# Four graph layers: two PSUM banks for the last graphs of layer 3, the last norms in pairs, and new orders on all engines

## The edit

For graphs from `LATE` on, layer 3 takes turns on two banks, so that a transpose waits for the dot product two graphs back. From `OWN_V3` on, the values of layer 3 go to two further banks in turns. For the last four graphs the power and the bias columns are made for two graphs at a time. The last graph is normalised on VectorE and stored by itself. On TensorE the values of layer 2 (`V2`) stand ahead of `DOT3`; on the other engines most blocks are the old cycle begun at another point, with some moved by a few places, and the preparation of weights stands at other steps.

```diff
-FIRST, LAST = HEAD - 1, G + OUT + 3
+FIRST, LAST = HEAD - 2, G + OUT + 2
...
+LATE = G - 9
+OWN_V3 = G - 6
...
+def l3_waits(g):
+
+    return g if g < LATE else g - 1
+
+
+def norms_at(s):
+
+    k = G + STAT3 - 1 - s
+    return () if k in (1, 3) else (col(s) - 1, col(s)) if k in (0, 2) else (col(s),)
...
+        def l3(g):
+            return b_xw0 if g >= LATE and (g - LATE) % 2 == 0 else b_l3
+
+        def v3(g):
+            return b_gate[:, D:2 * D] if g < OWN_V3 else (b_mix if g % 2 else b_y1)[:, 0:D]
...
-            sp.wait_ge(stored, 16 * (G // 2))
+            sp.wait_ge(out_done, G - 1)
+            sp.dma_start(out[G - 2], x[:, G - 2, :]).then_inc(stored, 16)
+            sp.wait_ge(last_done, 1)
+            sp.dma_start(out[G - 1], x[:, G - 1, :]).then_inc(stored, 16)
+            sp.wait_ge(stored, 16 * (G // 2 + 1))
...
@@ gpsimd @@
+                if 0 <= s - 1 < G + STAT3 and norms_at(s - 1):
+
+                    t = col(s - 1)
+                    wait(pool, veps0_done, s)
+                    wait(pool, veps_done, s - RES1, G + STAT3 - RES1)
+                    if len(norms_at(s - 1)) == 1:
+                        gp.tensor_tensor(rstd[:, 1:5, t], veps[:, 1:5, t], minus_half[:], ALU.pow).then_inc(rstd_done, 1)
+                    else:
+
+                        gp.tensor_tensor(rstd[:, 3, t - 1:t + 1], veps[:, 3, t - 1:t + 1], minus_half[:, 0:2], ALU.pow)\
+                            .then_inc(rstd_done, 2)
...
@@ vector @@
+                if at(s, OUT) == G - 1:
+
+                    t = col(G - 1 + STAT[3])
+                    dve.wait_ge(nb3_done, G)
+                    v.tensor_scalar(x[:, G - 1, :], x[:, G - 1, :], rstd[:, ROW[3], t:t + 1], nb[:, 0, t:t + 1],
+                                    ALU.mult, ALU.add).then_inc(last_done, 1)
...
@@ tensor @@
+                if (g := at(s - 1, V2)) is not None:
+                    wait(pe, res_done[2], g)
+                    wait(pe, res_done[3], s - 1 - GATE3 + 1, OWN_V3)
+                    times_x(b_gate[:, 0:D], lambda h, c: xt2[:, g % XT2, 2 * h + c, :], w2, D, 2 * D)\
+                        .then_inc(v_done[2], 1)
                 if (g := at(s, DOT3)) is not None:
                     pe.wait_ge(k_lo, g + 1)
-                    split_product(b_l3[:, 2 * ATT:3 * ATT], lambda h: a16[:, g % NA, h, :], lambda h: k16[:, g % 2, h, :],
+                    split_product(l3(g)[:, 2 * ATT:3 * ATT], lambda h: a16[:, g % NA, h, :], lambda h: k16[:, g % 2, h, :],
                                   True).then_inc(ak_done, 1)
...
+                if (g := at(s, TURN3)) is not None:
+                    pe.wait_ge(res_done[2], g + 1)
+                    wait(pe, dot_done[3], l3_waits(g))
+                    if g == LATE:
+                        pe.wait_ge(s0_done, G)
...
+                if (g := at(s, GATE3)) is not None:
+                    if g < OWN_V3:
+                        wait(pe, res_done[2], s - GATE2)
+                        wait(pe, res_done[3], g)
+                    else:
+
+                        pe.wait_ge(h1_done, G)
+                        pe.wait_ge(lk_done, G)
+                        pe.wait_ge(res_done[3], g - 1)
+                    times_x(v3(g), lambda h, c: xt3[:, g % XT3, 2 * h + c, :], w3, P, P + D)\
+                        .then_inc(v_done[3], 1)
...
```

More of the change, by code:

```diff
@@ L62 @@
 HI1A = 1
[L63 to L66, removed]
+HI2 = 4
+HI3 = 4
+MEAN_V2 = 3
+M2 = 4
 MEAN3 = 3
 SCORES = 1
-LO1B = 1
+LO1B = 0
 LO1A = 2
-BIAS = 3
+BIAS = 1
 SUM_QK2 = 2
 CENTRE_V2 = 3
-LO2 = 5
-CENTRE3 = 4
-LO3 = 9
+LO2 = 4
+CENTRE3 = 3
+LO3 = 10
 XTF = 4 * QUAD
@@ L379, in _ @@
             for s in range(FIRST, LAST):
-                if (g := at(s, OUT)) is not None and g % 2:
+                if (g := at(s, OUT)) is not None and g % 2 and g < G - 1:
                     sp.wait_ge(out_done, g + 1)
@@ L437, in _ @@
                     gp.tensor_tensor(x[:, g, :], x[:, g, :], s0[:, g % 2, 0:D], ALU.add).then_inc(res_done[0], 1)
-                if 0 <= s - 3 < G + STAT3:
-                    t = col(s - 3)
+                if (g := at(s - 3, STAT3)) is not None and norms_at(s - 3):
                     pool.wait_ge(rstd_done, s - 2)
-                    for n in (1, 0):
-                        gp.tensor_scalar(nb[:, n, t:t + 1], mv[:, 3 + n, t, 0:1], rstd[:, 3 + n, t:t + 1], -1.0,
-                                         ALU.mult, ALU.mult).then_inc(nb_done, 1)
+                    for t in norms_at(s - 3):
+                        gp.tensor_scalar(nb[:, 0, t:t + 1], mv[:, 3, t, 0:1], rstd[:, 3, t:t + 1], -1.0,
+                                         ALU.mult, ALU.mult).then_inc(nb3_done, 1)
+                if (g := at(s, MIX1)) is not None:
+                    r = g % 2
+                    pool.wait_ge(ex_done, g + 1)
+                    wait(pool, ty_done, g - 1)
+                    gp.tensor_tensor(alpha[:, r, :], adj[:, g, :], ex[:, r, :], ALU.mult).then_inc(alpha_done, 1)
                 if s == CENTRE_QK2:
@@ L465, in _ @@
             for s in range(FIRST, LAST):
[L466 to L473, removed]
+                if s == HI3:
+                    act.wait_ge(w3_centred, 2)
+                    sc.activation(w3[0][:], w3_f, ACT.Copy, scale=SCALE).then_inc(w3_hi, 1)
+                if (g := at(s - 1, L0)) is not None:
+                    act.wait_ge(h0_done, g + 1)
+                    sc.activation(s0[:, g % 2, 0:D], s0[:, g % 2, 0:D], ACT.Relu).then_inc(relu0_done, 1)
                 if (k := set_at(s - 1)) is not None:
@@ L478, in _ @@
                                   accum_out=psums[:, k, :]).then_inc(pexp_done, 1)
[L479 to L485, removed]
                 if (g := at(s - 1, L2)) is not None:
@@ L510, in _ @@
                     sc.activation(nat2[:, g % NAT2, 0, :], x[:, g, :], ACT.Copy).then_inc(hi2_done, 1)
+                if (g := at(s, NORM0)) is not None:
+                    t = col(g + STAT[0])
+                    act.wait_ge(nb0_done, g + 1)
+                    sc.activation(x[:, g, :], x[:, g, :], ACT.Identity, bias=nb[:, 1, t:t + 1],
+                                  scale=rstd[:, ROW[0], t:t + 1]).then_inc(norm0_done, 1)
                 if (g := at(s, L0)) is not None:
@@ L529, in _ @@
                     sc.activation(s1[:, g % 2, 0:D], s1[:, g % 2, 0:D], ACT.Relu).then_inc(relu1_done, 1)
[L530 to L536, removed]
+                if s == HEAD:
+                    for c in range(C):
+                        act.wait_ge(w0_loaded[c], 16)
+                        sc.activation(w0[0][:, c, :], w0_f[:, c, :], ACT.Copy, scale=SCALE).then_inc(w0_ready, 1)
                 if (g := at(s, L1)) is not None:
@@ L548, in _ @@
                         .then_inc(s0_done, 1)
+                if s == HI2:
+                    act.wait_ge(m2_done, 1)
+                    sc.activation(w2_f[:, :, 0:D], b_l2[:].rearrange("p (c e) -> p c e", c=C), ACT.Copy)\
+                        .then_inc(w2_hi, 1)
+                    act.wait_ge(w2_hi, 1)
+                    act.wait_ge(wv2_centred, 2)
+                    sc.activation(w2[0][:], w2_f, ACT.Copy, scale=SCALE).then_inc(w2_hi, 1)
+                if (g := at(s - 1, OUT)) is not None and g < G - 1:
+                    t = col(g + STAT[3])
+                    act.wait_ge(nb3_done, g + 1)
+                    sc.activation(x[:, g, :], x[:, g, :], ACT.Identity, bias=nb[:, 0, t:t + 1],
+                                  scale=rstd[:, ROW[3], t:t + 1]).then_inc(out_done, 1)
                 if (g := at(s, HEAD)) is not None and g % 2 == 0:
@@ L562, in _ @@
                         .then_inc(xt2_done, 1)
-                if (g := at(s + 1, HEAD)) is not None and g % 2 == 0:
+                if s == HI1B:
+                    act.wait_ge(w1b_loaded, 16)
+                    sc.activation(w1[0][:, :, 2 * D:3 * D], w1b_f, ACT.Copy, scale=SCALE).then_inc(w1b_hi, 1)
+                if (g := at(s + 2, HEAD)) is not None and g % 2 == 0:
                     if g == 2:
@@ L577, in _ @@
                     wait(act, dot_done[3], g - 1)
-                    sc.activation(qk[:, g % 2, :], b_l3[:, 0:2 * ATT], ACT.Copy,
+                    sc.activation(qk[:, g % 2, :], l3(g)[:, 0:2 * ATT], ACT.Copy,
                                   scale=rstd[:, ROW[2], t:t + 1]).then_inc(qk_saved, 1)
[L580 to L587, removed]
+                if (g := at(s + 1, MIX1)) is not None:
+                    act.wait_ge(xwa_done, g + 1)
+                    wait(act, res_done[1], g - 1)
+                    sc.activation(s1[:, g % 2, :], b_xw1[:], ACT.Copy, scale=1.0 / SCALE).then_inc(s1_done, 1)
+                    act.wait_ge(spread_done, g + 1)
+                    sc.activation(lk[:, g % 2, :], b_y1[:, D + 2:D + 2 + P], ACT.Prelu, bias=sj[:, g % 2, :],
+                                  alpha=SLOPE).then_inc(lk_done, 1)
+                if (g := at(s, L2)) is not None:
+                    act.wait_ge(ms2_done, g + 1)
```

(180 more changed lines are left out.)

253 lines of the change are left out of this document (60 added, 193 removed).

## What the kernel has to compute

```python
# layer 0
agg = (adj @ x) / max(rowsum(adj), 1e-6)
x = norm(x + relu(concat(x, agg) @ W.T))
# layer 1: transition T from exp(leaky_relu(sj + si)) * A, normalised by row
H = x @ Wk[0] + (T @ x) @ Wk[1] + (T @ T @ x) @ Wk[2] + biases
x = norm(x + relu(H))
# layer 2
w = softmax over nodes of sum_d(q * (adj @ k));   x = norm(x + w * (x @ Wv))
# layer 3, q and k of 64 features
w = softmax over nodes of sum_m((q @ k.T) * adj); x = norm(x + w * (x @ W_v.T))
```

## Where the time went without the edit

| | before |
|---|---|
| median of 3 runs | 557.85 us (556.61 to 558.07) |
| the profiled execution, its own time | 556.51 us |
| its span | 554.6 us |
| TensorE matmul busy | 536.1 us (97%) |
| VectorE busy | 485.3 us (88%) |
| ScalarE busy | 435.5 us (79%) |
| GpSimd busy | 342.9 us (62%) |
| mean granted clock of TensorE | 0.989 |

### One profiled run, no edit

How to read it: one execution, slowest core, us unless ns; L and a number is a source line. 1 busy time by engine, 2 the same in 40 slices (tenths; PEclk the granted TensorE clock), 3 DMA queues, 4 the chain that set the end, 5 groups by cost and what they waited for, 6 DMA issues and landing times. The chain is left out here.

```text
span 554.6 us, 15210 instructions
## 1 busy us (share of the span) xinstructions
PE 536.1 (97%) x4309; PEld 394.0 (71%) x4309; DVE 485.3 (88%) x2348; ACT 435.5 (79%) x1228; POOL 342.9 (62%) x570
## 2 busy tenths in 40 slices
PE   8999999999999999999999999999999999999972
PEld 3556777777777777777777777777777777777651
DVE  5888988998898899889889988898998889888984
ACT  5588887777787888788788888888888888787745
POOL 2677776656565656656565665656565665666645
PEclk9899999999999999999999999999999999999996
DMA  8623020020002121021212102121210000000013
GB/s 326 258 92 95 4 97 1 14 84 2 2 1 78 58 78 35 25 79 59 77 59 71 51 16 78 59 77 59 77 29 36 16 22 20 22 21 21 20 41 132
DMA packets 17416, 33.13 MB, mean 60 GB/s; under 512 B 1715, under 2 KB 10166, under 8 KB 17334
## 3 DMA queue, kind: packets, MB, share of 16 engines
q1 hardware_dynamic: 17046, 31.63, 17.4%
q10 hardware_dynamic: 288, 0.52, 0.3%
HBM read 23.76 MB, written 8.39 MB: 58 GB/s over the span
## 5 line engine op out<-in xcount | busy, mean ns | idle before, releaser
L844 PE MATMUL bank<-w_hi,xt 128*128 128x256 f16 (+3 forms) x1792 | 391.1, 296 | 3.2 <-DVE x L621 1.6
L844 PE MATMUL bank<-w_lo,xt 128*128 128x256 f16 (+3 forms) x896 | 262.1, 296 | 0.0
L844 PEld LDWEIGHTS bank<-w_hi,xt 128*128 128x128 f16 x1792 | 172.6, 99 | 69.6 <-issue 3.7
L422 POOL TENSOR_TENSOR rstd<-veps,minus_half 128x4 f32<-128x4 f32 x78 | 92.6, 1187 | 88.5 <-DVE veps L756 78.3
L437 POOL TENSOR_TENSOR x<-x,s 128x256 f32<-128x256 f32 x64 | 53.3, 833 | 108.8 <-ACT s L481 108.8
L844 PEld LDWEIGHTS bank<-w_lo,xt 128*128 128x128 f16 x896 | 87.7, 98 | 26.9 <-issue 0.3
L607 DVE BATCH_NORM_STATS2 bst<-x 128x6 f32<-128x256 f32 x256 | 101.1, 410 | 1.5 <-POOL x L437 1.1
L621 DVE SCALAR_TENSOR_TENSOR x<-bank,pcol,x 128x256 f32<-128x256 f32 x128 | 60.8, 479 | 1.0 <-PE bank L844 0.9
L469 ACT ACTIVATE s<-bank 128x512 f32<-128x512 f32 x64 | 38.2, 597 | 24.4 <-PE bank L844 20.1
L542 ACT ACTIVATE y<-bank 128x256 f32<-128x256 f32 x64 | 24.6, 384 | 37.9 <-PE bank L844 37.8
L431 POOL TENSOR_TENSOR s<-s,bias 128x256 f32<-128x256 f32 x64 | 46.7, 729 | 0.0
(11 more groups left out here) (123 smaller groups left out, 1160.9 us busy)
## 6 DMA issues: line engine op xcount, KB each, us to landing
x<-in_x SPq DMA_DIRECT2D x16, 512.0 KB, 4.8
out_x<-x SPq DMA_DIRECT2D x32, 256.0 KB, 2.3
xt_f<-in_x_t SPq DMA_DIRECT2D x15, 512.0 KB, 4.4
adj<-in_adj_t SPq DMA_DIRECT2D x16, 256.0 KB, 4.4
x<-in_w ACTq DMA_DIRECT2D x2, 256.0 KB, 4.4
xt_f<-in_x_t SPq DMA_DIRECT2D x2, 256.0 KB, 4.4
adj<-in_w1a SPq DMA_DIRECT2D x1, 512.0 KB, 6.1
adj<-in_wqk SPq DMA_DIRECT2D x1, 512.0 KB, 8.3
```

What stands on the lines that cost most here:

```text
L422: gp.tensor_tensor(rstd[:, 1:5, t], veps[:, 1:5, t], minus_half[:], ALU.pow).then_inc(rstd_done, 1)
L844: m = mm(dst, left(a), right(b), start=first and n == 0, stop=last and n == 2, skip_group_check=True)
```

## Timing with the edit

The kernel now needs 0.62% less time.

| | before | after |
|---|---|---|
| median of the runs | 557.85 us (556.61 to 558.07) | 554.02 us (553.82 to 554.17) |
| the profiled execution, its own time | 556.51 us | 554.02 us |
| its span | 554.6 us | 551.7 us |
| TensorE matmul busy | 536.1 us | 535.3 us |
| VectorE busy | 485.3 us | 491.0 us |

The ratio is 0.9938 with a 95% interval of 0.9924 to 0.9953: the kernel is 3.8 us faster by the medians. The two profiled spans differ by 2.9 us, the profiled executions' own times by 2.5 us. The 0.4 us between those two lies outside the span: the time is 1.9 to 2.0 us longer than the span in all executions of the kernel before, and 2.3 to 2.4 us longer in all those of the kernel after. What separates 2.5 us from 3.8 us is the scatter of the kernel before, 1.5 to 2 us; on the two chips of the experiments its medians were 556.77 and 556.63 us, over 20 and 23 runs.

The account below looks back on a forecast made before the run. TensorE was taken to bound the steady stretch, and the chain through VectorE the end. The terms 1.5 + 1.6 + 1.3 + 0.3 = 4.7 us led from 557.85 to 553.2 us, range 550.8 to 556.3 us.

Parts of the forecast that it names:

- The middle: Steady stretch, TensorE matmuls busy 120.00 of 120 us: no column taken away, orders nearly the old cycle, so nothing expected.
- First term: Drain, between q, k and adj times k: layer 2 values fill TensorE's 3.8 us wait, next transpose freed; 1.5 us.
- The bound by VectorE: Drain: VectorE, busy 8.84 of 10 us, leaves only about an eighth of such a stretch to win.
- Second term: End of the drain: last values ready beforehand in banks of their own, last addition follows at once; 1.6 us.
- Third term: Last two graphs: one power operation for both takes away 1.0 us, bias work between about 0.3 us.
- fourth: Very end: last norm of 0.60 us on VectorE and the smaller store give perhaps 0.3 us.
- The filling stretch: Start of the kernel, rearranged too: priced at zero, with 1.5 us either way.
- The way to a slower kernel: Middle: late operands stall TensorE 0.1 us for each of 64 graphs, 6.4 us, giving 559.6 us; slower by over 0.3%: 0.06.

## Looking back

### Why the prediction was nearly right

The main cause of the measured 3.8 us is the drain of the last graphs, from about 494 us on, where TensorE has gaps and VectorE answers them; the middle gave nothing. In the two traces the drain is 3.34 us shorter and the stretch before it 0.44 us longer. Three parts of it are nearly alike: layer 3's chain (1.30 us), the last values and statistics (0.88 us) and the last norms (1.16 us). The first takes two edits together: the values of layer 2 ahead of adj times k, and a second bank. From a landmark at 494 us, the second product of layer 1 of graph 59, to adj times k of graph 62 the old orders took 44.29 us with one bank and 44.28 us with two, so the bank by itself gives nothing there. The new orders took 46.24 us with one and 43.47 us with two. That is 0.82 of the 1.30 us; the other 0.48 us lies between adj times k of graphs 62 and 63, where the place of the values plays no part: 3.48 us before, 3.22 us with the banks put alone into the old kernel, 3.00 us after.

**The middle gives nothing.** The prediction put it at zero. Right: 306.28 us for the same stretch in both traces, with matmuls busy 120.00 of 120 us.

**First term: the wait for k and the next transpose, 1.5 us.** Right in size, which is in part luck: the stretch to the last adj times k is 1.30 us shorter. The prediction took the two edits, the values of layer 2 ahead of adj times k and the second bank, as two helps to the same gap and missed that the first loses without the second. With two banks, putting the values of layer 2 back behind adj times k cost 1.0 us (555.01 us against 554.02 us; 0.96 us in the traces from the landmark at 494 us to adj times k of graph 62); the wait for k rose from 1.8 to 4.1 us. With one bank the new place cost 0.7 us (558.62 against 557.89 us, on two chips and with executions that scatter by 2 us; 0.67 us in the traces over the same stretch): the values no longer stand between adj times k and the next transpose, and cover nothing of the dot product, so that the waits for it are 2.4 us in place of 1.1 us; and they wait themselves for VectorE's additions, 0.7 us in two waits. The whole change with one bank for layer 3 took 558.62 us, slower than the kernel before. The bound by VectorE, by which the term was sized, agrees with the trace: it is busy 9.57 of 10 us there now, up from 8.84.

**Second term: the last values ready beforehand, 1.6 us.** Right in mechanism, too large in size. The last addition follows the one before it in 1.12 us instead of 2.11 us, and adj times k to the last addition is 1.13 us shorter. But the last graph's statistics now follow later, since those of the graph before stand ahead of them, and 0.25 us come back before the last variance, so 0.9 us are left. The product's 1.45 us, on which the term rested, was at half clock. In a run of the kernel after with one bank for layer 3's values and full clock the distance was 1.48 us, so that the bank was worth 0.36 us. By the medians that kernel took 555.06 us, 1.0 us over the kernel after; the difference of the two readings is open. So part of the 0.99 us that the distance shrank is the clock's, which the prediction did not see in its 1.45 us.

**Third term: one power for two graphs, 1.3 us, and fourth, the last norm and store, 0.3 us.** Of the 1.6 us forecast the two give 1.16 us in the traces: the last variance to the end of the last norm took 3.25 us and takes 2.09 us. The power was mis-sized: taken back alone, single powers cost 0.68 us in the trace and 0.5 us by the medians (554.53 us), since a power for the graph before can begin while the last graph's statistics are taken. The kernel before already shows it:

```profile
548.18 1.02 POOL L422 TENSOR_TENSOR rstd<-veps,minus_half 128x4 f32<-128x4 f32 x1 [0.38 <-DVE veps L719]
548.77 0.17 DVE L719 SCALAR_TENSOR_TENSOR veps<-veps,mv 128x3 f32<-128x3 f32 x1
```

The first of the two powers starts 0.59 us ahead of the last variance, so taking it away could not give its whole 1.02 us. The norm itself takes 0.41 us on VectorE for 0.60 us on ScalarE. The smaller store gave nothing: from norm to end it is 2.58 us in both. Outside the span the new kernels even lose about 0.4 us: the time is 1.9 to 2.0 us over the span in all executions of the two kernels with the old orders and the old store, and 2.1 to 2.4 us in all of those with the new. Which edit does that was not tried.

**The filling stretch at zero, with 1.5 us either way.** It is 0.44 us longer, all of it before 65 us. About 0.3 us of that is the new orders': from 28 to 65 us seven kernels with them take 36.96 to 36.98 us, two without them 36.67 and 36.71 us. The rest is within the scatter of the first 28 us. Which of the moved blocks does it was not tried.

**The way to a slower kernel**, an order that stalls TensorE in each step of the middle, did not come: there is no listed wait between 80 and 480 us. The real danger lay in the drain. With the new orders and without banks and paired powers the kernel took 560.06 us, 3.3 us over the kernel before. One part of that is the dot product, which nothing on TensorE covers now: six waits of together 2.4 us, for one of 0.4 us. VectorE's order, where it stands behind work of other graphs, has a smaller share, about 0.2 us in each of two waits of 0.63 us. What else in the new orders costs time was not taken apart.

In sum, 4.7 us were forecast and the traces show 2.9 us, the medians 3.8 us. The medians of the kernel before were 557.85 us at first and about 556.7 us in 43 later runs on two chips; against those the gain is 2.7 us, and the two profiled executions differ by 2.5 us. So the forecast was too high by about 2 us, and the first median of the kernel before makes it look better than it was.

How the gain divides: the banks put alone into the old kernel gave 0.9 us (ratio 0.9986, from 0.9977 to 0.9995). From that kernel's 555.77 us to 554.02 us it is 1.75 us, of which the place of the layer 2 values is 1.0 us and the paired powers are 0.5 us, as their removals show. The rest, about 0.25 us, is less than the scatter and stays open.

### What to carry to other kernels

Where a pipeline drains, a wait is filled by what stands ahead of it, but the filler is then missing where it stood before; look at what it used to hide there, and give that its own buffer in the same change. Test such pairs as a square: each edit alone can be worth nothing or cost time, and the two together can still win. Before sizing a term by a product near the end, look at the granted clock of that product.

### What the runs showed of the hardware

In all nine traces the granted clock falls to half somewhere in the last 16 us, once TensorE has had gaps, and not at the same time in each: at 541.6 us the earliest, and in five of them only behind the last product. Busy time by stretch (length, matmul, weight load, VectorE, ScalarE, GpSimd; clock, DMA share, GB/s) of the kernel before, of the kernel after, and of the one with layer 2's values put back behind adj times k:

```profile
546.00:548.00 2.00, 1.44 (x6) 0.69 (x6) 1.02 (x5) 2.00 (x6) 1.71 (x4) 0.50 0.78 267
```

```profile
544.00:546.00 2.00, 0.72 (x7) 0.40 (x5) 1.73 (x8) 1.63 (x4) 0.59 (x1) 0.91 0.60 203
546.00:548.00 2.00, 0.00 (x0) 0.00 (x0) 0.89 (x5) 1.09 (x2) 1.25 (x4) 0.50 0.57 191
```

```profile
542.00:544.00 2.00, 1.80 (x11) 1.33 (x12) 1.02 (x7) 0.14 (x1) 0.97 (x1) 0.55 0.18 57
544.00:546.00 2.00, 1.81 (x11) 1.08 (x9) 1.43 (x8) 1.44 (x5) 0.55 (x3) 0.60 0.00 0
546.00:548.00 2.00, 0.60 (x6) 0.29 (x3) 1.67 (x7) 1.47 (x3) 0.71 (x1) 1.00 0.68 231
```

In the kernel before the fall, from 2.4 to 1.2 GHz, catches the last product. In the kernel after, the last matmul starts at 544.45 us and the fall finds nothing left to slow. With the values put back it comes at about 542 us, behind a stretch from 530 us on in which no listed wait of TensorE was longer than 1.0 us, and the clock is full again by 546 us, when TensorE had been busy 1.80 and 1.81 of 2 us; that profiled execution, at 555.99 us, was 1.0 us over the median of its kernel. A matmul of 256 columns starts every 0.21 us in the last product of the kernel before and every 0.11 us in that of the kernel after. The Trainium skill (TensorE: Matmul & The Clock Gate, Part 1: The HAM clock gate) says that the clock gate passes half of the pulses when TensorE was little active and gives full rate back under activity; here the trace agrees, with both levels and the gaps ahead of the fall. That the same fall makes the scatter of the kernel before (555.92 to 558.09 us in 43 runs, against 553.82 to 554.17 us in five of the kernel after) fits these numbers but was not isolated, and it is not the only source. The execution of the kernel with the banks in the old orders that took 557.37 us, 1.6 us over its median, was at full clock until its last product had ended. Its delay arose before 29.67 us, with the clock at half in this stretch of the fill:

```profile
20.00:22.00 2.00, 2.00 (x6) 1.02 (x5) 1.65 (x6) 0.69 (x2) 2.00 (x4) 0.50 1.04 401
```

In the kernel before the fill has such a stretch too, earlier, at about 13 to 17 us. Whether its place makes the delay was not tried.
